# A fused gated attention and low-rank feed-forward block: first loads in quarters, a new load order for batch 1, and a new order of its work on four engines

### What is the reference?

```python
# first half, per batch; the 256 channels stand in 8 groups
t, p, g = Wt @ ctx, Wp @ layernorm(x), Wg @ ctx
att = sum(p * g) per group
y = Wz_group @ (att * t)
x1 = x + tanh(g_xattn) * (groupnorm(y) * gn_w + gn_b + ctx)
# second half, per row of x1
xf = layernorm(x1)
combine = top-2 of 8 softmax(xf @ W_router.T), renormalised
lora = ((xf @ A.T) * combine) @ B.T * 2
out = x1 + tanh(g_ffn) * (xf @ W_base.T + b_base + lora)
```

### What was edited?

The first columns of x and ctx come in four pieces each instead of two, and their Gram product runs quarter by quarter, in one go, ahead of the product of wt and wz; the load of wt is issued once the second quarter of x is in. Fewer warming products stand at the start. On the load queue the columns of batch 1 (four loads of 512 KB) go ahead of chunk 0, and x of batch 1 (two of 512 KB) ahead of chunk 1. In batch 1, `early_y(1, 1)` goes ahead of the first transposes, `exps(0, 1)` ahead of `context(2)`, `hct_low(0, 1)` ahead of `new_residual(1)`, and GpSimd's `rstd_x1(1)` behind `ctx_low(2, 1)`; for batch 2 each sum of inputs follows its statistics. The loop over batches 2 to 6 has the same instructions as before.

```diff
-WARM = 18
+WARM = 14
 ...
-            for h in range(2):
-                sp.dma_start(cd_first[:, kh(h), :], ctx_cols[0][:, kh(h), :]).then_inc(cd_first_loaded[h], 16)
-                sp.dma_start(xd_first[:, kh(h), :], x_cols[0][:, kh(h), :]).then_inc(xd_first_loaded[h], 16)
+            for q in range(QUARTERS):
+                ks = slice(q * KQ, (q + 1) * KQ)
+                sp.dma_start(cd_first[:, ks, :], ctx_cols[0][:, ks, :]).then_inc(cd_first_loaded[q], 16)
+                sp.dma_start(xd_first[:, ks, :], x_cols[0][:, ks, :]).then_inc(xd_first_loaded[q], 16)
 ...
+            load_cols(1)
             for h in range(2):
                 load_half(0, h)
-            load_cols(1)
             for t in range(T):
                 load_ctx(1, t)
+            for t in range(T):
+                load_x(1, t)
             for h in range(2):
                 load_half(1, h)
-            for t in range(T):
-                load_x(1, t)
 ... GpSimd
-            step(1, True)
+            residual(0)
+            rstd_group(1)
+            cd_low(2, 0)
+            cd_low(2, 1)
+            add(0, 0)
+            rstd_x(2)
+            ctx_low(2, 0)
+            ctx_low(2, 1)
+            rstd_x1(1)
+            add(0, 1)
 ... ScalarE
-            act.dma_start(wt_raw[:, :, :], wt.rearrange("(t p) c -> p t c", p=P)).then_inc(wt_loaded, 16)
             act.wait_ge(wz_cleared, 1)
 ...
+            act.wait_ge(xd_first_loaded[1], 16)
+            act.dma_start(wt_raw[:, :, :], wt.rearrange("(t p) c -> p t c", p=P)).then_inc(wt_loaded, 16)
             act.wait_ge(m_done, 1)
 ...
             hct_high(0, 0)
+            exps(0, 1)
             context(2)
-            exps(0, 1)
             finish(0, 0)
 ... VectorE
             group_scalars(1)
+            hct_low(0, 1)
             new_residual(1)
-            hct_low(0, 1)
 
             def next_inputs(b):
                 for t in range(T):
                     x_stat(b, t)
                     x_scalars(b, t)
-                sum_inputs(b, 0)
+                    if is_batch(b, 2):
+                        sum_inputs(b, t)
+                if not is_batch(b, 2):
+                    sum_inputs(b, 0)
                 x_shifts(b)
-                sum_inputs(b, 1)
+                if not is_batch(b, 2):
+                    sum_inputs(b, 1)
 ... TensorE
-            wait_cd(pe, 0, 0)
-            wait_xd(pe, 0, 0)
-            for t in range(T):
-                early_gram(0, t, 0)
+            for q in range(QUARTERS):
+                pe.wait_ge(cd_first_loaded[q], 16)
+                pe.wait_ge(xd_first_loaded[q], 16)
+                for t in range(T):
+                    early_gram(0, t, q, QUARTERS)
             pe.wait_ge(wt_loaded, 16)
 ...
-            wait_cd(pe, 0, 1)
-            wait_xd(pe, 0, 1)
-            for t in range(T):
-                early_gram(0, t, 1)
             pe.wait_ge(wm_copied, 1)
 ...
             early_y(1, 0)
+            early_y(1, 1)
             transposes(0, (0, 1))
-            early_y(1, 1)
             ctx_rows(1)
```

More of the change, by code:

```diff
@@ L55, in gated_block_kernel @@
     KH = KD // 2
+    QUARTERS = 4
+    KQ = KD // QUARTERS
     PARTS = ((0, 0), (1, 0), (0, 1))
@@ L213, in gated_block_kernel @@
         ctx_first_loaded = [sem(f"ctx_first{t}_loaded") for t in range(T)]
-        xd_first_loaded = [sem(f"xd_first{h}_loaded") for h in range(2)]
-        cd_first_loaded = [sem(f"cd_first{h}_loaded") for h in range(2)]
+        xd_first_loaded = [sem(f"xd_first{q}_loaded") for q in range(QUARTERS)]
+        cd_first_loaded = [sem(f"cd_first{q}_loaded") for q in range(QUARTERS)]
         x_loaded = [sem(f"x{t}_loaded") for t in range(T)]
@@ L331, in wait_xd @@
         def wait_xd(engine, b, h):
[L333 to L336, removed]
+            engine.wait_ge(xd_loaded[h], count(16, b - 1, 16))
         def wait_cd(engine, b, h):
[L340 to L343, removed]
+            engine.wait_ge(cd_loaded[h], count(16, b - 1, 16))
         def s_bank(b, t):
@@ L529, in step @@
                 residual(i - 1)
-                if is_batch(i, 1):
-                    rstd_group(i)
                 if prepare:
@@ L534, in step @@
                     cd_low(i + 1, 1)
-                if not is_batch(i, 1):
-                    rstd_group(i)
+                rstd_group(i)
                 rstd_x1(i)
@@ L1127, in gram_ready, with early_gram @@
                     pe.wait_ge(cd_lo_ready, split_count(2, b, 2))
-            def early_gram(b, t, h):
+            def early_gram(b, t, part, parts):
                 weights, moving = (xd_raw, cd_raw) if b else (xd_first, cd_first)
-                for k in range(h * KH, (h + 1) * KH):
+                for k in range(part * KD // parts, (part + 1) * KD // parts):
                     last = nc.tensor.matmul(s_bank(b, t), weights[:, k, t * P:(t + 1) * P], moving[:, k, :],
                                             start=k == 0, stop=k == KD - 1)
-                if h == 1:
+                if part == parts - 1:
                     last.then_inc(s_done, 1)
@@ L1293, in _ @@
             wait_xd(pe, 1, 0)
-            early_gram(1, 0, 0)
+            early_gram(1, 0, 0, 2)
             sum_means(0)
-            early_gram(1, 1, 0)
+            early_gram(1, 1, 0, 2)
             sum_vars(0)
@@ L1300, in _ @@
             for t in range(T):
-                early_gram(1, t, 1)
+                early_gram(1, t, 1, 2)
             for t in range(T):
```

### What did one profiled run look like?

One profiled execution on the slowest core, in us unless ns is written; L12 is line 12 of the kernel. 1 busy time (PEld: TensorE's weight loads), 2 busy tenths in 40 slices (PEclk: granted clock), 3 DMA queues, 4 the chain that ended last, 5 costly groups with the idle time before them and its releaser, 6 DMA issues.

```text
span 382.2 us, 6331 instructions
## 1 busy us (share of the span) xinstructions
PE 368.0 (96%) x2164; PEld 349.2 (91%) x2164; DVE 253.8 (66%) x701; ACT 169.0 (44%) x283; POOL 187.8 (49%) x119
## 2 busy tenths in 40 slices
PE   7998999687999999999999999999999999999996
PEld 7866889686999999999999999999899999998996
DVE  1388986996587865876678765876778765463601
ACT  1376766134654348244563347342572342043030
POOL 0065999458432694038541785137640682032511
PEclk9999999798999999999999999999999999999999
DMA  7999902046403164040812146030821210001102
GB/s 236 390 401 384 375 10 110 2 164 191 190 6 111 56 192 192 3 161 22 305 57 94 70 133 251 0 126 39 280 104 55 110 55 3 0 3 55 57 0 110
DMA packets 16704, 48.76 MB, mean 128 GB/s; under 512 B 2097, under 2 KB 6321, under 8 KB 16689
## 3 DMA queue, kind: packets, MB, share of 16 engines
q1 hardware_dynamic: 15952, 48.28, 34.9%
q10 hardware_dynamic: 736, 0.30, 0.3%
HBM read 40.18 MB, written 8.39 MB: 127 GB/s over the span
## 4 chain that ended last, share of the span: by engine, by line
PE 80%; POOL 9%; issue 3%; DVE 3%; DMA 2%; ACT 1%; SPq 0%; DVEq 0%; POOLq 0%
PE bank L1103 58%; PE bank L1113 8%; PE bank L1219 5%; POOL w_ext_lo L500 3%; PE bank L1133 3%; PE bank L1189 3%; DMA xd_first<-in_x_cols 2%; PE bank L1150 2%; POOL resid L488 1%; POOL cd_lo L471 1%; POOL b_up_lo L524 1%; PE bank L1159 1%; DVE xt_lo L913 1%; POOL x_rstd L460 1%; DVE x_stats L784 1%
## 5 line engine op out<-in xcount | busy, mean ns | idle before, releaser
L1103 PE MATMUL bank<-w_ext_hi,xt_hi 128*128 128x384 f32 (+1 forms) x384 | 133.2, 347 | 0.7 <-DVE xt_lo L913 0.7
L1103 PE MATMUL bank<-w_ext_lo,xt_hi 128*128 128x384 f32 (+1 forms) x384 | 130.4, 340 | 0.0
L1103 PE MATMUL bank<-w_ext_hi,xt_lo 128*128 128x384 f32 (+1 forms) x384 | 130.3, 339 | 0.0
L1103 PEld LDWEIGHTS bank<-w_ext_hi,xt_hi 128*128 128x128 f32 x384 | 73.5, 191 | 1.7 <-DVE xt_lo L913 0.9
L1103 PEld LDWEIGHTS bank<-w_ext_hi,xt_lo 128*128 128x128 f32 x384 | 73.1, 190 | 0.5 <-issue 0.2
L1103 PEld LDWEIGHTS bank<-w_ext_lo,xt_hi 128*128 128x128 f32 x384 | 72.9, 190 | 0.0
L494 POOL TENSOR_TENSOR fin<-fin,resid 128x1024 f32<-128x1024 f32 x15 | 35.9, 2393 | 20.8 <-ACT fin L637 20.8
L637 ACT ACTIVATE fin<-bank,fin_shift,fin_scale 128x384 f32<-128x384 f32 (+1 forms) x45 | 25.2, 630 | 33.8 <-PE bank L1219 29.3
L471 POOL TENSOR_TENSOR cd_lo<-cd_raw,cd_hi 128x1024 fp32r<-128x1024 f32 x12 | 28.5, 2395 | 22.3 <-ACT cd_hi L581 22.3
L488 POOL TENSOR_TENSOR resid<-x,tf_bias 128x1024 f32<-128x1024 f32 x16 | 38.0, 2395 | 0.5
L611 ACT ACTIVATE y<-x,x_neg_mean 128x1024 f32<-128x1024 f32 x16 | 18.4, 1152 | 38.1 <-DVE x_var L906 38.1
(11 more groups left out here) (136 smaller groups left out, 699.4 us busy)
## 6 DMA issues: line engine op xcount, KB each, us to landing
out<-fin SPq DMA_DIRECT2D x15, 512.0 KB, 2.6
cd_raw<-in_ctx_cols SPq DMA_DIRECT2D x14, 512.0 KB, 6.9
xd_raw<-in_x_cols SPq DMA_DIRECT2D x14, 512.0 KB, 7.7
cs_raw<-in_ctx SPq DMA_DIRECT2D x14, 512.0 KB, 4.7
x_w<-in_x SPq DMA_DIRECT2D x14, 512.0 KB, 3.2
w_ext_raw<-in_w_ext_t SPq DMA_DIRECT2D x4, 768.0 KB, 14.3
w_ext_raw<-in_w_ext_t SPq DMA_DIRECT2D x2, 784.0 KB, 12.0
cd_first<-in_ctx_cols SPq DMA_DIRECT2D x2, 512.0 KB, 6.7
```

The costliest lines, as they stand in the source:

```text
L1103: last = nc.tensor.matmul(dst, w_at(weights[a], k), m_at(moving[c], k), start=(k == 0 and (a, c) == PARTS[0]), stop=(k == steps - 1 and (a ...
```

### How fast was the old version?

| | |
|---|---|
| median of three runs | 382.4 us (382.38 to 382.41) |
| profiled execution: its time / its span | 384.04 us / 382.2 us |
| TensorE busy | 368.0 us (96%) |
| VectorE, ScalarE, GpSimd busy | 253.8, 169.0, 187.8 us |
| granted TensorE clock, mean | 0.986 |
| issue of first half of chunk 0 | 9.25 us |
| last wait of TensorE before its loop | 2.3 us, for `cs_lo`, ended at 91.72 us |

### Faster or slower?

Slower: a run takes 2.3% more time than it did.

The changed kernel takes 391.75 us (median of four runs, 388.95 to 391.95) against 382.39 us: a ratio of 1.0228, 95% interval 1.0182 to 1.0274. It is slower by 9.4 us, and lies outside the range that was forecast.

A forecast was written before the change was run, and what follows sets the result against it. TensorE was taken to bound the kernel, with shifts summed at its wait for `cs_lo`: some 6 us lost by the loads against 5 gained by the reordering, 1.3 us longer, giving 383.7 us, range 380.8 to 386.0.

The forecast's parts named there:

- some 6 us lost by the loads: Start of the kernel: late chunk 0 delays the Gram product some 3.5 us, statistics perhaps 1, clock 1 to 2.
- 5 us gained by the reordering: Batch 1, up to the wait for `cs_lo`: shorter VectorE chain plus a TensorE wait removed, 5 us at most.
- TensorE's wait for `cs_lo`: Last TensorE wait before the loop, ending at 91.72 us; a shift there goes through to the end.
- shortens VectorE's chain by 3.8 us: VectorE's chain to `cs_lo`: 2.94 us wait for `prob` gone, about 0.9 us from summing batch 2's inputs earlier.
- a wait of TensorE that goes: Batch 1: `early_y(1, 1)` ahead of the transposes removes a TensorE wait of 1.16 us.
- wait of 2.94 us for `prob`: VectorE in batch 1: `exps(0, 1)` ahead of `context(2)` removes this wait of 2.94 us.
- chunk 0 would come 5 us later: Load queue: 2.1 MB of columns ahead at 400 GB/s; first conversion begins near 26.5 us instead of 21.67.
- hold ScalarE, and with it the Gram product of batch 1: ScalarE's last y copy moves from 24.57 to about 29 us; TensorE's Gram product waits some 3.5 us.
- the quarters at the start would hide behind that wait: Start of the kernel: the quarters' effect hides behind the new wait caused by late chunk 0.
- 1 to 2 us for one spell at half clock: After the new Gram wait: a clock drop, like the 0.66 after a wait near 70 us, adds 1 to 2 us.

### Why was the prediction wrong?

The forecast was 383.7 us, in a range of 380.8 to 386.0; the kernel took 391.75 us. The direction was right, the size was not. It set some 6 us lost by the loads against 5 us gained by the reordering. It added both up at TensorE's wait for `cs_lo`, from which a shift was to go through to the end, and that held: the wait ended 6.89 us later, and the traces differ by 7.7.

**The main cause.** Both halves of the change make the kernel slower, and they add up. With the loads alone (quarters, fewer warming products, late wt, new load order) it took 388.3 us, 5.7 more than before; with the new order of batch 1 alone it took 385.73 us, 3.1 more. The loads are the larger half and cost about what was forecast for them. The order cost 3.1 us where a gain of 5 was forecast, and there lies the error of 8 us: VectorE's operations that moved forward run beside GpSimd's, take two to three times as long and lose 6.1 us by it, and the products of TensorE behind this chain lose 2.2 us more at half clock.

**The step that failed: the gain of the reordering.** The prediction said that the reordering shortens VectorE's chain by 3.8 us, 5 us with a wait of TensorE that goes. It gave those 5 us as if VectorE's operations kept their lengths when they move. The wait of 2.94 us for `prob` did go, as said, and VectorE reached its two `xd_lo` 4.7 us earlier than with the loads alone (72.78 us for 77.47). But that moved `xd_lo` forward into GpSimd's `cd_lo`, which in the kernel before had ended at 71.44 us, 0.27 us ahead of the first `xd_lo`. Side by side, two `xd_lo` took 6.69 us in place of 2.35, and the next sum of x1 3.00 us in place of 1.28: 6.1 us lost there against 4.7 gained. The wait for `cs_lo` ended 1.1 us later than with the loads alone (98.61 us for 97.49).

That the neighbour is the cause is shown by a kernel in which GpSimd waits until those VectorE operations are done: they took 2.35 and 1.27 us, and the time fell from 391.75 to 385.86 us although `cd_lo` came 6.3 us later. The wait for `cs_lo` ended 4.8 us earlier, and the products behind it kept the full clock. That kernel is 3.2 us above before, where the loads alone are 5.7 above. So with the neighbour held back the order is worth some 2.5 us, still not 5: TensorE then waited 3.15 us for the late `cd_lo`.

The Trainium skill, SBUF — State Buffer, "SBUF: two separate sides", says that VectorE and GpSimd share one pair of ports under an exclusive lock: of a VectorE operation with two inputs in SBUF and a GpSimd operation that reads SBUF, the one that starts first holds it for its whole instruction. The trace agrees: one `xd_lo` took 3.38 us beside GpSimd and 1.22 us alone, and GpSimd's own `cd_lo` grew from 4.70 to 5.72 us a pair. One after the other, two `xd_lo` of 1.22 us and two `cd_lo` of 2.35 us make 7.1 us; all four together took 6.8 us (72.67 to 79.47).

**The loads: right in size, not in what held.** The prediction said that chunk 0 would come 5 us later and hold ScalarE, and with it the Gram product of batch 1, until near 29.6 us, and that the quarters at the start would hide behind that wait. Chunk 0 did come later (27.9 us for 21.67). But the wait at the start was the longer one: the load of wt, issued at 7.47 us behind megabytes of other loads, took 10.64 us, and TensorE stood 2.85 us for it. TensorE then ran at half clock from 18 to 25 us, and the Gram product began at 32.04 us. So the start did not hide behind the wait for chunk 0 but hid that wait. The two overlap: with wt first again the kernel still took 390.9 us, since ScalarE then waited 4.04 us for chunk 0; with only the old load order 390.55 us; with both undone 387.45 us. That the loads' 5.7 us came out near the 6 of the forecast is in part luck, as the wait for wt was not in it.

The prediction left out that wt would be late, though the load's place in the diff showed it. The profile before bore on it: small loads on ScalarE's queue, issued while the other queue was full, took about 8 us to land there (`gates`, 1 KB, 8.3 us). That the other loads in flight made wt late is argued from this; no kernel tested it by itself.

The Trainium skill, DMA: Bandwidth & Descriptors, "Issuing engines are not separate DMA queues", says that loads issued by different engines run on the same 16 DMA engines and interleave. The trace agrees: wt, on ScalarE's queue, landed at 18.1 us, and the first x of batch 0, issued on SyncE's queue 0.7 us earlier, was first used at 17.71 us.

**The quarters.** They let TensorE start earlier, at 6.07 us for 9.18. The last piece landed later, at 13.2 us in the changed kernel, where the second half had landed at 11.8. The Gram product of batch 0 still ended earlier, at 15.3 us for 17.2, as only a quarter of it was left by then; but the product of wt, which had run at 12.71 us between the halves, now came behind it. With wt first and the old load order, the Gram product of batch 1 started 3.8 us late (29.91 us), in an execution in which the start ran partly at half clock. With wt first and the new load order the start kept the full clock, and TensorE had done all that stands ahead of that Gram product at 28.3 us, some 2 us late. Which part of that is due to the smaller pieces, to the product of wt standing behind all of them, and to the fewer warming products, was not separated.

**The clock.** The forecast counted 1 to 2 us for one spell at half clock. Two occurred: at the front from 18 us, and from 90 to 103 us around the wait for `cs_lo`, where twelve products took 5.08 us. With the loads alone that wait was only 0.95 us, the clock stood at 1.00, and the twelve products took 2.85 us. These 2.2 us and the 1.1 us by which the wait ended later make the 3.4 us between the two traces (389.9 and 386.5 us): of what the new order costs, the larger part is the clock. The profiled execution of before had half clock there too, for part of its 4.36 us; its mean granted clock was 0.986. Ten of fourteen other runs of before had 0.995 or 0.996 and took 382.2 to 382.9 us. If those ran the twelve products at full clock, that explains 1.5 of the 1.6 us by which the profiled one is longer, but no trace of such a run shows it.

What made the clock fall is open. In all five kernels in which the wait for `cs_lo` was 6.7 us or longer, the products behind it began at half clock. But in two of them, the changed kernel and the new order alone, the clock fell some 2 us before that wait began. A wait of 2.16 us (GpSimd held back) left it full, and one of 2.32 us (before) did not.

### What carries over to other kernels?

A wait that a reordering removes is worth its length only if what moves forward does not land beside an operation of the other engine; look at what GpSimd does in the window that VectorE's operations move to, not only at what they waited for. When two loads feed one product, price each by what is outstanding when it is issued: a small load issued late queues with megabytes, and undoing one delay shows little while a second one of the same length stands behind it. Cutting a load in pieces moves the first use forward, but here the last piece landed 1.4 us later or more, so look at what stands behind the last piece.

### What did the runs show that was not expected?

Adding a wait made the kernel quicker: GpSimd stood idle 6.78 us for VectorE, and the time fell by 5.9 us. Half the clock was granted in the whole stretch of 92 to 98 us, in which TensorE did nothing, and for most of the 5.08 us behind it; it had fallen 2 us before TensorE stopped. The load of 256 KB took 5.7 us to land in one run in which it was issued first, 7.4 us in the kernel before, and 10.64 us when it was issued 6.5 us later.
